# A decoder kernel on one core: the eight products of the rope tables move from GpSimd's queue to VectorE's

## The chip, the cores and the metric

One core of one Trainium2 chip runs the whole program. The metric is the device time of one execution in microseconds. Each variant is executed several times and the median is compared. One execution is also taken by the hardware profiler; all rows in this document come from such profiled executions.

## The reference

The program computes two decoder layers over a batch of 16 sequences of 64 tokens with 256 features (1024 tokens, eight tiles of 128 rows). What matters here, cut to its core:

```python
x = x + _L0_attn_ref(_layernorm(x), ...)             # 16 heads, no mask
x = x + _L0_xattn_ref(_layernorm(x), ctx, mask, ...) # cross attention
x = x + _L0_ffn_ref(_layernorm(x), ...)              # 32 experts, 4 per token
x = x + _L1_attn_ref(_layernorm(x), w_qkv, w_o)      # causal attention
x = x + _L1_xattn_ref(_layernorm(x), ctx, pos, ...)  # cross attention with rope
x = x + _L1_ffn_ref(_layernorm(x), ...)              # 64 experts, 8 per token

def _rope(x, pos):                                   # in _L1_xattn_ref
    freqs = pos * inv_freq                           # 64 frequencies
    emb = concatenate((freqs, freqs), axis=-1)
    return x * cos(emb) + _rotate_half(x) * sin(emb)

# q and k are normalised first: w * x * rsqrt(mean(x*x) + eps)
```

The norm weights `w` of queries and keys are per feature, so the kernel multiplies them into the tables of cosines and sines once. These multiplications are the eight products: (cosine or sine) x (key rows or query rows) x (first or second half of the head).

## The kernel before, in words

All activations stay in SBUF in the tile `x` (128 x 8 x 256). Every engine runs its own instruction stream in the order in which the code writes it, and the streams meet only at semaphores. There is no scheduler: the loops with `at(n, step)` are the order.

The stages follow each other: the first two attentions (tag `a0`), the 32 experts of the first layer (`moe_slots`), the causal attention (tag `a1`, the causal stage), then the cross attention with rope and the 64 experts (`attention_and_experts`). The expert outputs lie in DRAM in `slots_out`; they are brought back by indirect DMAs that GpSimd issues (`SlotRows.fetch`, four rows of 256 features per token, buffers for three tiles), and VectorE adds each of them, weighted, to `x` (`SlotRows.add`, four instructions per tile, L2184). These additions are the first work of the causal stage.

In the causal stage, VectorE does for tile n in this order: the masked keys (`k_mask`, L710), the normalisation of tile n+1 (`norm_b`, L700), the normalising of tile n-2's attention output (`o_norm`, L757 and L759), the additions of tile n+2 (L2184), the maximum of the scores (`soft`, L741 and L743), the residual of tile n-2 (L778) and the statistics of tile n+2 (`norm_a`, L691 to L695). ScalarE takes the exponentials (L387) after `soft`, and TensorE's score products (L555 and L563) of a tile wait for the exponentials and copies of the tile before. GpSimd, beside the fetches (L2175), computes the inverse root for each normalisation (`root`, L293).

The rope tables are made in steps spread over `moe_slots` (VectorE), then by ScalarE's sines (`sines`, L1022), and last by the eight products (`product`, L1035), each an elementwise product of two SBUF operands into SBUF. With 16 key columns and 8 query columns of 64 frequencies, a product has 1024 or 512 elements per partition. Each increments `made`; VectorE waits for `made` = 8 at the start of the cross attention.

## Time and profile before

| | us |
|---|---|
| median of three runs | 895.1 |
| the three runs | 895.1, 902.59, 893.3 |
| the profiled execution | 898.42 |
| its span | 896.6 |
| TensorE busy (share of the span) | 797.0 (89%) |
| VectorE busy | 665.6 (74%) |
| ScalarE busy | 546.4 (61%) |
| GpSimd busy | 303.3 (34%) |

The span is the stretch from the first to the last instruction that the profiler sees; 1.8 us lie around it. Shares of busy time are means over stages with different limits; the stage that the change touches lasts some 95 us, so it is read by itself below. In the rows PE is TensorE, PEld its weight load, DVE VectorE, ACT ScalarE, POOL GpSimd. Tile names in the rows are those of the buffer first placed there: `xraw` is where the rope tables lie, `red` holds the sines and cosines.

### The profile page before, as it was taken

The page shows a single profiled execution, that of the slowest core. Times are in us where ns is not written, and L with a number is a line of the kernel's source. Part 1 is how long each engine was busy: PE and PEld are TensorE (multiplying, and loading weights), DVE is VectorE, ACT ScalarE, POOL GpSimd, SP SyncE. Part 2 cuts the span into 40 slices and gives each one's busy share as a digit, 9 for nine tenths or more (in the row PEclk, how much of TensorE's full clock was granted, in tenths as well). Part 3 has the DMA queues.
Part 4 walks back from the last instruction along what each step waited for, and adds up shares of the span by engine and source line. Part 5 has one row for each costly group of instructions (what it writes and reads, how often), then busy time and mean ns, then how long its engine had stood idle before and what let it go on. Part 6 is the DMA issues. An engine that isn't in the chain of part 4 may idle for free.

```text
span 896.6 us, 16465 instructions
## 1 busy us (share of the span) xinstructions
PE 797.0 (89%) x5603; PEld 532.8 (59%) x5610; DVE 665.6 (74%) x1391; ACT 546.4 (61%) x1727; POOL 303.3 (34%) x265
## 2 busy tenths in 40 slices
PE   5987887769997488868999999999999999999997
PEld 4776775448785367625677777678644444444443
DVE  5757677869884689449999999897766666666665
ACT  3767566258776176736878777777544444554443
POOL 2113344640000866137545556460212222221120
PEclk9999899589999689979999999999999999999999
DMA  8980000148994221010000000001254444434331
GB/s 303 407 329 2 25 31 31 55 151 284 312 334 167 86 65 38 1 56 1 1 1 2 1 1 1 2 1 45 68 153 124 124 123 121 115 113 118 110 102 47
DMA packets 36336, 90.82 MB, mean 101 GB/s; under 512 B 6566, under 2 KB 9385, under 8 KB 35882
## 3 DMA queue, kind: packets, MB, share of 16 engines
q1 hardware_dynamic: 31898, 80.90, 27.6%
q0 software_dynamic: 3072, 8.30, 2.9%
q8 instruction: 39, 0.64, 0.3%
q10 hardware_dynamic: 1296, 0.73, 0.3%
q14 instruction: 31, 0.25, 0.1%
HBM read 67.71 MB, written 22.29 MB: 100 GB/s over the span
## 4 chain that ended last, share of the span: by engine, by line
PE 46%; DVE 6%; ACT 2%; POOL 1%; issue 1%; DMA 1%; DVEq 0%; SPq 0%; ACTq 0%
PE xpr L1712 9%; PE xps L1712 9%; PE xpr L1602 7%; PE xpo L1736 4%; PE xpt L1736 4%; PE xpo L1649 4%; PE xps L1617 3%; PE xpo L1639 3%; PE xpt L1659 2%; PE xpt L1625 1%; DVE xqr L1930 1%; POOL xsr L1259 1%; DVE xt L1916 1%; DVE xqr L1913 1%; DVE xmx L1935 0%
## 5 line engine op out<-in xcount | busy, mean ns | idle before, releaser
L1274 POOL TENSOR_TENSOR m1ws<-rows,m1ws 128x768 f16<-128x768 f32 x32 | 52.5, 1641 | 190.7 <-ACT rows L1556 167.4
L1423 ACT ACTIVATE xsq<-xt 128x512 f16<-128x512 f32 x64 | 40.3, 629 | 113.6 <-DVE xt L2016 111.8
L1712 PE MATMUL xpr<-red,m1ws 128*128 128x512 f16 x384 | 88.1, 379 | 0.2 <-DVE xt L2016 0.2
L1254 POOL TENSOR_TENSOR xqr<-xqr,xt 128x512 f32<-128x512 f32 x48 | 66.1, 1380 | 53.7 <-DVE xt L1916 53.2
L1712 PE MATMUL xps<-red,m1ws 128*128 128x512 f16 x360 | 82.6, 379 | 0.0
L2034 DVE TENSOR_TENSOR xsq<-xt,xsq 128x512 f16<-128x512 f32 x64 | 45.2, 706 | 43.5 <-ACT xsq L1423 43.4
L2175 POOL DMA_INDIRECT rows<-slots_out,slot x32 | 33.0, 1031 | 106.9 <-DMA slots_out<-rows 98.7
L1712 PEld LDWEIGHTS xpr<-red,m1ws 128*128 128x128 f16 x384 | 37.5, 98 | 45.1 <-issue 0.7
L1712 PEld LDWEIGHTS xps<-red,m1ws 128*128 128x128 f16 x360 | 35.2, 98 | 42.3
L1350 ACT ACTIVATE xsq<-xpr 128x128 f32<-128x128 f32 x192 | 50.5, 283 | 15.8 <-PE xpr L1602 15.6
L1602 PE MATMUL xpr<-xparts,xhs 128*128 128x512 f16 x192 | 49.9, 400 | 5.7 <-DVE xt L1916 4.1
L1259 POOL TENSOR_TENSOR xsr<-xsv,neghalf 128x16 f32<-128x16 f32 (+1 forms) x16 | 39.7, 2482 | 37.6 <-DVE xsv L1923 37.5
L1602 PE MATMUL xpr<-xparts,xkv 128*128 128x512 f16 x192 | 46.7, 379 | 2.6 <-DVE xt L1916 2.5
L1362 ACT ACTIVATE xE<-xps,xnb 128x128 f32<-128x128 f32 x128 | 45.6, 389 | 2.9 <-DVE xnb L1937 2.8
L1649 PE MATMUL xpo<-xwo,xOT 128*128 128x256 f16 x384 | 46.7, 273 | 0.0
L1930 DVE TENSOR_TENSOR xqr<-xqr,xsr 128x512 f32<-128x512 f32 x48 | 45.7, 966 | 1.0 <-POOL xsr L1259 1.0
L1736 PE MATMUL xpo<-xsq,m1ws 128*128 128x512 f16 x186 | 45.1, 379 | 0.2 <-DVE xsq L2034 0.2
L1736 PE MATMUL xpt<-xsq,m1ws 128*128 128x512 f16 x186 | 45.0, 379 | 0.0
L1649 PEld LDWEIGHTS xpo<-xwo,xOT 128*128 128x128 f16 x384 | 37.6, 98 | 6.5
L1350 ACT ACTIVATION_READ_ACCUMULATOR xsq<-xpr 128x1 f32 x192 | 41.1, 214 | 0.0
L2232 POOL DMA_INDIRECT slots_in<-m0h,slot x32 | 33.5, 1047 | 20.1 <-DVE slot L2395 13.1
L1617 PE MATMUL xps<-xKT,xQT 128*128 128x128 f32 x256 | 34.7, 280 | 2.8 <-ACT xE L1362 2.8
(331 smaller groups left out, 2082.9 us busy)
## 6 DMA issues: line engine op xcount, KB each, us to landing
rows<-in_m_w SPq DMA_DIRECT2D x33, 384.0 KB, 4.4
slots_in<-m0h SPq DMA_DIRECT2D x1, 8192.0 KB, 27.2
m0rg<-in_m_wgu SPq DMA_DIRECT2D x16, 512.0 KB, 6.1
rows<-slots_in SPq DMA_DIRECT2D x32, 256.0 KB, 4.0
slots_out<-rows SPq DMA_DIRECT2D x32, 256.0 KB, 3.3
turns<-wt_dram SPq DMA_DIRECT2D x20, 256.0 KB, 3.9
red<-wt_dram SPq DMA_DIRECT2D x20, 256.0 KB
ang<-wt_dram SPq DMA_DIRECT2D x18, 256.0 KB, 3.9
```

The source lines that it names most:

```text
L1254: pool.tensor_tensor(blk, blk, t2[:, k % 2, :, :], ALU.add).then_inc(add_ok, 1)
L1259: pool.tensor_tensor(sr[:, c], sv[:, c], neghalf[:, 0:1].to_broadcast([P, c.stop - c.start]), ALU.pow).then_inc(sr_ok, 1)
L1274: pool.tensor_tensor(split_of(p, u)[:, 1, :], raw[:, u, :], split_of(p, u)[:, 0, :], ALU.subtract).then_inc(prep_ok, 1)
L1350: ins = act.activation(sq[:, SQI[k] % 2, j, :], p_r[k % 2][:, j, :], ACT.Square, accum_out=ss[:, c:c + 1])
L1362: ins = act.activation(E[:, c, :], p_s[k % 2][:, i, :], ACT.Exp, bias=nb[:, c:c + 1], scale=XSCALE, accum_out=sm[:, c:c + 1])
L1602: ins = pe.matmul(p_r[k % 2][:, :, :].rearrange("p h d -> p (h d)"), lhs, rhs, start=(i == 0), stop=(i == 5))
L1617: ins = pe.matmul(p_s[k % 2][:, i, :], QT[:, b, h:h + 2, :].rearrange("p h q -> p (h q)"), KT[:, KVH * b + h // 4, :], start=True, stop=True)
L1649: ins = pe.matmul(p_o[u][:, 0:D], OT[:, so, h, :, :].rearrange("p b q -> p (b q)"), wo.of(sw, h), start=(h == 0 and sw + so == 0), stop=(h ...
L1712: ins = pe.matmul(bank, part(p, u, sw, c, which), hx[:, sh, c, CH * q:CH * q + CH], start=(i == 0), stop=(i == 5))
L1736: ins = pe.matmul(p_y[c][q][:, :], split_of(p, u)[:, sw, GU + P * c:GU + P * c + P], ap[:, k, sa, :], start=(first and i == 0), stop=False ...
L1930: dve.tensor_tensor(blk, blk, bcast(sr[:, 4 * i:4 * i + 4], 2, XD), ALU.mult).then_inc(scaled, 1)
L2034: dve.tensor_tensor(ap[:, k, 1, :], ac[:, k, :], ap[:, k, 0, :], ALU.subtract).then_inc(al_ok, 1)
```

## The change

The eight products leave GpSimd's stream in the causal stage. On VectorE, products 0 and 1 stand ahead of the first row addition of tile 0, products 2, 3 and 6 between the four additions of tile 0, products 4 and 5 behind the output normalising of tile 6, and product 7 behind that of tile 7. The numbers choose the table: 0 to 3 cosines, 4 to 7 sines; 2, 3, 6 and 7 are those of 512 elements.

```diff
@@ -315,14 +315,12 @@
                 root(0)
                 slots.fetch(pool, 1, 3)
                 slots.fetch(pool, 2, 0, 1)
-                slots.rope.product(pool, 2)
                 for n in range(1, NT):
                     if n + 1 < NT:
                         slots.fetch(pool, n + 1, 2, 3)
                     root(n)
                     if n + 2 < NT:
                         slots.fetch(pool, n + 2, 0, 1)
-                    slots.rope.product(pool, (2, 3, 6, 7, 0, 1, 4, 5)[n])
             else:
                 if route:
                     pool.wait_ge(zeroed, 3)
@@ -793,8 +791,17 @@
                     at(n, k_mask)
                     at(n + 1, norm_b)
                     at(n - 2, o_norm)
-                    if n + 2 < TILES:
+                    if n == -2:
+                        slots.rope.product(dve, 0)
+                        slots.rope.product(dve, 1)
+                        slots.add(dve, 0, 2, 3, 6)
+                    elif n + 2 < TILES:
                         slots.add(dve, n + 2)
+                    if n == TILES:
+                        slots.rope.product(dve, 4)
+                        slots.rope.product(dve, 5)
+                    if n == TILES + 1:
+                        slots.rope.product(dve, 7)
                     at(n, soft)
                     at(n - 2, residual)
                     at(n + 2, norm_a)
@@ -1021,7 +1028,7 @@
         act.wait_ge(self.step, 9 + 3)
         act.activation(self.red[:, :, :, :], self.red[:, :, :, :], ACT.Sin).then_inc(self.trig, 1)
 
-    def product(self, pool, i):
+    def product(self, dve, i):
 
         sine, which, half = i // 4, i // 2 % 2, i % 2
         r = (slice(0, B), slice(B, NTAB))[which]
@@ -1031,8 +1038,8 @@
             dst, w = self.tab_s, self.nw[:, which, 0:RH] if half else self.neg[:, which, :]
         else:
             dst, w = self.tab_c, self.nw[:, which, mine]
-        pool.wait_ge(self.trig, 1)
-        pool.tensor_tensor(dst[:, r, mine], self.red[:, 1 - sine, r, :], bcast(w, 1, n), ALU.mult).then_inc(self.made, 1)
+        dve.wait_ge(self.trig, 1)
+        dve.tensor_tensor(dst[:, r, mine], self.red[:, 1 - sine, r, :], bcast(w, 1, n), ALU.mult).then_inc(self.made, 1)
 
 
 SQI = {0: 0, 1: 1, 2: 2, 3: 3, 4: 4, 6: 5}
@@ -2176,10 +2183,12 @@
                                     bass.IndirectOffsetOnAxis(ap=self.slot[:, 0, n, k:k + 1], axis=0),
                                     bounds_check=SLOTS - 1, oob_is_err=False).then_inc(self.fetched[n % NROWS][k], 16)
 
-    def add(self, dve, n):
+    def add(self, dve, n, *between):
 
         xt = self.C["x"][:, n, :]
         for k in range(K0):
+            if 0 < k <= len(between):
+                self.rope.product(dve, between[k - 1])
             dve.wait_ge(self.fetched[n % NROWS][k], 16 * (n // NROWS + 1))
             dve.scalar_tensor_tensor(xt, self.rows[:, n % NROWS, k, :], self.w4[:, n, k:k + 1], xt, ALU.mult, ALU.add).then_inc(self.summed, 1)
             dve.wait_ge(self.summed, K0 * n + k + 1)
```

GpSimd, from the start of its part of the causal stage. Before:

```order
L2175 DMA rows<-slots_out,slot 128x256 x3
L293 TENSOR_TENSOR a1mv<-a1mv,neghalf 128x1
L2175 DMA rows<-slots_out,slot 128x256 x3
L1035 TENSOR_TENSOR xraw<-red,nw 128x8x64
L2175 DMA rows<-slots_out,slot 128x256 x2
L293 TENSOR_TENSOR a1mv<-a1mv,neghalf 128x1
L2175 DMA rows<-slots_out,slot 128x256 x2
L1035 TENSOR_TENSOR xraw<-red,nw 128x8x64
L2175 DMA rows<-slots_out,slot 128x256 x2
L293 TENSOR_TENSOR a1mv<-a1mv,neghalf 128x1
```

And now:

```order
L2182 DMA rows<-slots_out,slot 128x256 x3
L293 TENSOR_TENSOR a1mv<-a1mv,neghalf 128x1
L2182 DMA rows<-slots_out,slot 128x256 x5
L293 TENSOR_TENSOR a1mv<-a1mv,neghalf 128x1
L2182 DMA rows<-slots_out,slot 128x256 x4
L293 TENSOR_TENSOR a1mv<-a1mv,neghalf 128x1
L2182 DMA rows<-slots_out,slot 128x256 x4
```

The products (L1035) are gone from between the fetches, and nothing else has moved: the fetches up to the next root now follow each other.

VectorE, at the start of its part of the causal stage. Before:

```order
L2643 SCALAR_TENSOR_TENSOR c_wk<-m0ph,c_wq 128x256 x2
L683 UNCONDITIONAL_BRANCH
L2184 SCALAR_TENSOR_TENSOR x<-rows,w,x 128x256 x4
L691 BN_STATS a1st<-x 128x6
L693 BN_AGGR a1mv<-a1st 128x2
```

And now:

```order
L2652 SCALAR_TENSOR_TENSOR c_wk<-m0ph,c_wq 128x256 x2
L681 UNCONDITIONAL_BRANCH
L1042 TENSOR_TENSOR xraw<-red,nw 128x16x64 x2
L2193 SCALAR_TENSOR_TENSOR x<-rows,w,x 128x256
L1042 TENSOR_TENSOR xraw<-red,nw 128x8x64
L2193 SCALAR_TENSOR_TENSOR x<-rows,w,x 128x256
L1042 TENSOR_TENSOR xraw<-red,nw 128x8x64
L2193 SCALAR_TENSOR_TENSOR x<-rows,w,x 128x256
L1042 TENSOR_TENSOR xraw<-red,nwneg 128x8x64
L2193 SCALAR_TENSOR_TENSOR x<-rows,w,x 128x256
L689 BN_STATS a1st<-x 128x6
```

Two products stand ahead of the first addition and one behind each of the next three, and the statistics of tile 0 behind all of them.

VectorE, at the end of the causal stage. Before:

```order
L757 RECIPROCAL a1rs<-m0py 128x16
L759 TENSOR_TENSOR m0rd<-m0py,a1rs 128x256
L778 TENSOR_TENSOR x<-x,m0py 128x256
L757 RECIPROCAL a1rs<-m0py 128x16
L759 TENSOR_TENSOR m0rd<-m0py,a1rs 128x256
L778 TENSOR_TENSOR x<-x,m0py 128x256
```

And now:

```order
L755 RECIPROCAL a1rs<-m0py 128x16
L757 TENSOR_TENSOR m0rd<-m0py,a1rs 128x256
L1042 TENSOR_TENSOR xraw<-red,nwneg 128x16x64
L1042 TENSOR_TENSOR xraw<-red,nw 128x16x64
L776 TENSOR_TENSOR x<-x,m0py 128x256
L755 RECIPROCAL a1rs<-m0py 128x16
L757 TENSOR_TENSOR m0rd<-m0py,a1rs 128x256
L1042 TENSOR_TENSOR xraw<-red,nw 128x8x64
L776 TENSOR_TENSOR x<-x,m0py 128x256
```

Two products have come between the output normalising of tile 6 and its residual (L776, L778 before), and one ahead of the last residual.

## Rows read from the trace of the kernel before

**Rows 1.** Stretches: length, then busy of PE, PEld, DVE, ACT, POOL; granted clock.

```profile
334.50:343.90 9.40, 7.67 (x85) 6.23 (x86) 9.08 (x16) 6.53 (x26) 7.45 (x7) 1.00 0.23 68
343.90:353.10 9.20, 7.70 (x85) 6.24 (x86) 8.95 (x13) 6.23 (x25) 7.68 (x6) 1.00 0.15 47
353.10:361.20 8.10, 7.64 (x86) 6.21 (x86) 7.78 (x16) 6.30 (x25) 2.80 (x2) 1.00 0.00 1
361.20:368.90 7.70, 7.62 (x85) 6.21 (x86) 4.50 (x10) 6.00 (x24) 0.06 (x1) 1.00 0.01 2
```

**Rows 2.** Groups of instructions, 289 to 384 us: busy us, mean ns | idle before.

```profile
L2175 POOL DMA_INDIRECT rows<-slots_out,slot x32 | 33.0, 1031 | 106.9 <-DMA slots_out<-rows 98.7 <-issue 7.9 <-DVE x L2184 0.3
...
L2184 DVE SCALAR_TENSOR_TENSOR x<-rows,w,x 128x256 f32<-128x256 f32 x32 | 24.4, 763 | 13.1 <-DMA rows<-slots_out,slot 12.4
...
L700 DVE TENSOR_SCALAR m0h<-x,a1mv 128x256 f32<-128x256 f32 x8 | 8.3, 1040 | 0.8 <-POOL a1mv L293 0.8
```

**Rows 3.** Instructions in order of time: start us, us, what [idle before <-releaser].

```profile
333.70 4.59 DVE L2184 SCALAR_TENSOR_TENSOR x<-rows,w,x 128x256 f32<-128x256 f32 x4
...
335.11 2.38 POOL L1035 TENSOR_TENSOR xraw<-red,nw 128x1024 f32<-128x1024 f32 x1
...
338.33 1.22 DVE L741 TENSOR_REDUCE a1mx<-m0px 128x16 f32<-128x1024 f32 x1
...
343.93 0.38 PE L555 MATMUL m0px<-m0h,a1ident 128*128 128x512 bf16 x1 [0.62 <-ACT m0rg L372]
```

**Rows 4.** Instructions in order of time, one tile later.

```profile
349.97 1.28 DVE L710 TENSOR_TENSOR m0h<-m0ps,hmask 128x512 f32<-128x512 f32 x2
...
350.68 2.33 POOL L1035 TENSOR_TENSOR xraw<-red,nwneg 128x1024 f32<-128x1024 f32 x1
...
351.17 2.00 DVE L700 TENSOR_SCALAR m0h<-x,a1mv 128x256 f32<-128x256 f32 x1
...
353.71 2.04 DVE L2184 SCALAR_TENSOR_TENSOR x<-rows,w,x 128x256 f32<-128x256 f32 x4
```

**Rows 5.** Instructions in order of time, first tiles of the causal stage.

```profile
299.75 0.66 PE L492 MATMUL m0py<-ident,m0h 128*128 128x128 f32 x2 [14.08 <-DVE m0h L700]
...
302.78 1.28 POOL L1035 TENSOR_TENSOR xraw<-red,nw 128x512 f32<-128x512 f32 x1
...
306.82 0.38 PE L555 MATMUL m0px<-m0h,a1ident 128*128 128x512 bf16 x1 [2.16 <-DVE m0h L710]
...
307.23 0.47 DVE L700 TENSOR_SCALAR m0h<-x,a1mv 128x256 f32<-128x256 f32 x1 [0.77 <-POOL a1mv L293]
...
307.62 3.69 DVE L2184 SCALAR_TENSOR_TENSOR x<-rows,w,x 128x256 f32<-128x256 f32 x4
...
311.34 1.22 DVE L741 TENSOR_REDUCE a1mx<-m0px 128x16 f32<-128x1024 f32 x1
...
316.51 1.03 PE L555 MATMUL m0px<-m0h,a1ident 128*128 128x512 bf16 x2 [4.53 <-ACT m0rg L372]
```

**Rows 6.** Two stretches, columns as in the first group.

```profile
316.50:322.10 5.60, 5.58 (x31) 3.64 (x32) 3.97 (x6) 1.53 (x6) 3.88 (x5) 0.50 0.28 83
...
288.00:289.00 1.00, 0.00 (x0) 0.00 (x0) 0.00 (x0) 1.00 (x2) 0.00 (x0) 0.57 0.01 2
```

**Rows 7.** The page's costliest groups: VectorE, both inputs in SBUF.

```profile
L2034 DVE TENSOR_TENSOR xsq<-xt,xsq 128x512 f16<-128x512 f32 x64 | 45.2, 706 | 43.5 <-ACT xsq L1423 43.4
```

**Rows 8.** Instructions in order of time, where the products will stand.

```profile
286.19 2.75 ACT L1022 ACTIVATE red<-red 128x3072 f32<-128x3072 f32 x1
...
292.27 0.48 DVE L2184 SCALAR_TENSOR_TENSOR x<-rows,w,x 128x256 f32<-128x256 f32 x1 [7.79 <-DMA rows<-slots_out,slot]
...
293.65 0.48 DVE L2184 SCALAR_TENSOR_TENSOR x<-rows,w,x 128x256 f32<-128x256 f32 x1 [0.89 <-DMA rows<-slots_out,slot]
...
378.49 0.42 DVE L778 TENSOR_TENSOR x<-x,m0py 128x256 f32<-128x256 f32 x1 [3.56 <-PE m0py L614]
...
383.07 0.42 DVE L778 TENSOR_TENSOR x<-x,m0py 128x256 f32<-128x256 f32 x1 [2.13 <-PE m0py L614]
```

## The prediction, made before the change was run

> **What bounds the kernel now.** I read the page first (TensorE is busy 89% of the span), then the stretch that the diff touches: the second attention (tag `a1`, "the causal stage"), from its first row addition at 292.27 us to its last residual at 383.07 us [rows 8]. Everything behind it starts from its last residual and is not edited, so the change is worth what it moves that end, and no more. [rows 1] cuts the stage at the start of the score products of tiles 3 to 7, one tile a piece: 9.4, 9.2, 8.1 and 7.7 us. TensorE has 7.62 to 7.70 us of work in each; only the last piece is as long as that. In the first two VectorE is the full engine (9.08 of 9.40 and 8.95 of 9.20). So TensorE's floor is about 7.7 us a tile, and VectorE sets the pace above it.
>
> VectorE's own work is not that long. [rows 2] has the 32 row additions at 763 ns in the mean and the 8 normalisations (L700) at 1040 ns, while an addition with nothing beside it takes 0.48 us [rows 8] and four in a row 2.04 us [rows 4]. The excess is 24.4 − 8 × 2.04 = 8.1 us and 8.3 − 8 × 0.42 = 4.9 us (0.42 as the residual has it, which is as wide, [rows 8]; one normalisation in [rows 5] took 0.47), some 13 us in all, against 14.6 us of products on GpSimd. [rows 3] shows one hold and what it costs. Four additions start at 333.70 and take 4.59 us; GpSimd's 1024-wide product runs from 335.11 to 337.49. The maximum (L741), on which the exponentials wait, starts at 338.33 only, right behind the additions, and the next score products start at 343.93. In [rows 4] the normalisation that starts 0.5 us into a product takes 2.00 us and ends with the product, while L710, which reads PSUM and one SBUF operand, starts ahead of it and takes its usual 1.28 us for two.
>
> **The change, part by part.**
>
> *Products leave GpSimd.* Eight instructions: four of 512 elements (1.28 us, [rows 5]) and four of 1024 (2.38 us, [rows 3]), 14.6 us of GpSimd's queue. GpSimd is not full; what leaves with them is the hold on VectorE and the place in the queue ahead of fetches and roots. Three places pay:
>
> 1. *The first tiles.* The product at 302.78 stands ahead of two fetches and the root that the normalisation of tile 1 waits for (307.23, idle 0.77 for GpSimd, [rows 5]). Without it fetches and root come 1.28 us earlier; VectorE's own work ahead of it ends earlier too, as the addition at 303.06 was held. Then the four additions of tile 2 take 3.69 us; free they take 2.04, which is 1.65 less. Their last row was fetched 1.28 us earlier as well, so it is there. The maximum of tile 0 comes at 311.34 − 1.28 − 1.65 = 308.4 us. The score products of tile 0 start at 306.82 at the latest and are done by then. ScalarE's exponentials hang on the maximum and the score products of tile 1 (316.51) on them. **2.9 us earlier.**
> 2. *Scores of tile 1 to scores of tile 2.* TensorE is at half clock and busy for nearly all of it [rows 6], and the holds lie beside that. Without the clock: **0**.
> 3. *Scores of tile 3 to tile 6.* With no holds the piece falls to the floor: (9.4 + 9.2 + 8.1) − 3 × 7.7 = 3.6 us. VectorE then has 9.08 − 2.55 = 6.5 us (2.55 = 4.59 − 2.04) of work in a piece and is not the bound. GpSimd is busy 7.45 us there, 2.38 of them the product, so it is no bound either [rows 1, 3]. What is late next is TensorE, at 7.62 us of 7.70. I take **3.5 us**.
>
> *The clock.* TensorE stands still for 4.53 us ahead of the scores of tile 1 [rows 5]. Its granted clock falls from 2.4 to 1.2 GHz ahead of their restart and stays there from 316.5 to 322.1 (0.50, [rows 6]), so 5.6 us of work ran at half speed. At full speed this is 2.8 us less (half of 5.6). In the changed kernel TensorE's work ahead of the wait ends about 1 us earlier (at most the 1.28 of step 1) and the scores come 2.9 us earlier, so the idle is some 4.5 − 1.9 = 2.6 us. The level also fell at 288.1 (0.57 in that microsecond, [rows 6]), 2.5 us after TensorE's last work in the stage before, which ended at 299.75 − 14.08 = 285.67 [rows 5]. So it can still fall, but not as surely, and not ahead of the restart. Bounds 0 and 2.8 us; I take **0.5 us**, near the low end, by that second row.
>
> *Products come to VectorE.* No row of before has this product on VectorE. The nearest are a 512-element f32-in tensor_tensor with both inputs in SBUF, 706 ns [rows 7], and a 1024-element reduction, 1.22 us [rows 3]; I take 0.70 and 1.22. The upper bound is GpSimd's own 1.28 and 2.38 us, the lower the 0.64 us (1.28 for two, [rows 4]) of a product that reads PSUM.
> - Products 0 and 1 (1024 each) may start when the sines end, 286.19 + 2.75 = 288.94 [rows 8], and take 2.44 us: until 291.4. The first row arrives at 292.27, after 7.79 us of idle. Hidden, 0.9 us to spare.
> - Products 2, 3 and 6 (512 each) stand between the four additions of tile 0, the last three of which wait for their rows (0.89 us the one at 293.65, [rows 8]). 0.70 us fits, with some 0.1 to 0.2 us to spare.
> - Products 4 and 5 (1024 each, 2.44 us) stand behind the normalising of tile 6's output, ahead of a residual that waits 3.56 us for TensorE. Product 7 stands ahead of the last residual, which waits 2.13 us [rows 8]. Hidden.
> - The cross attention's VectorE waits for all eight; the last is done ahead of the last residual, so nothing new. ScalarE and TensorE wait for no product.
>
> Sum: 2.9 + 3.5 + 0.5 = **6.9 us**, all on the path, as nothing behind the stage has an own start. From the profiled execution (898.4 us, span 896.6): 891.5 us. That execution is 3.3 us over the median of the three runs, so the median should go from 895.1 to **888.2 us**.
>
> **The rivals.**
>
> *A. The clock stays up* (the level does not fall at the shorter idle). 2.9 + 3.5 + 2.8 = 9.2 us: 885.9. For it: the idle is 1.9 us shorter. Against: the fall at 288.1. Chance 0.2.
>
> *B. Products hold the fetches.* The five early products run beside back-to-back fetches, and the front of the stage hangs on these. The 32 fetches of before took 33.0 us, 1.03 in the mean [rows 2], with additions beside many of them, so all holds so far come to about 1 us over 1.00 each: the low end is nothing. Full holds would be 2.0 us (the two long ones) + 3 × 0.7 = 4.1 us. Then 6.9 − 4.1 = 2.8 us are left: 892.3. Against it: that mean of 1.03. Chance 0.12. The Trainium skill, in "SBUF — State Buffer", under "SBUF: two separate sides", calls the pair of ports that VectorE and GpSimd share an exclusive lock: the first to start keeps it for its whole instruction, and a VectorE instruction with two SBUF inputs is in the contest against a GpSimd instruction that reads SBUF. The trace agrees where the product holds the additions (4.59 us against 2.04). By that rule the moved products may hold a fetch, which reads its indices from SBUF.
>
> *C. The holds stay.* Some held instructions began before the product did, inside a fetch; if the fetches hold VectorE, only the queue place is won: 1.3 us, 893.8. Against: the additions between the first fetches took 0.48 us [rows 8], and the hold in [rows 4] began inside a product. Chance 0.05.
>
> *D. Slower: the products stretch on VectorE.* Place: around the first additions, and ahead of tile 6's residual. If each takes f times my 0.70 and 1.22 us, the additions of tile 0 end at 288.94 + 2.44 f + 2.10 f + 4 × 0.48 instead of 296.8 (293.65 + 2 × 1.33 + 0.48), and the tail adds 2.44 f − 3.56. At GpSimd's own durations this loses 8.6 − 5.9 = 2.7 and 4.8 − 3.6 = 1.2 us, still 3.0 us faster. The gain is gone at f = 2.35 (1.6 and 2.9 us); at f = 4, 12.2 us are lost in front, 6.2 and 0.7 in the tail, against 6.9 won: 907.3. For it: the holds between these two engines reached 2.55 us, and these products stand among back-to-back fetches. Against: [rows 4] has four additions unheld, and the additions between the first fetches took 0.48 us [rows 8]. Chance 0.03.
>
> **How the numbers follow.** Forecast 0.6, with its own range 886.5 to 890; A 0.2, B 0.12, C 0.05, D 0.03. The three runs of before spread from 893.3 to 902.6, so a median of such runs is itself uncertain by 2 to 3 us, which I add on both sides. The range is 883.5 to 893.8: it takes in A, B and C and leaves out D and the scatter's ends. A measurement of this kernel tells about 1% (9.0 us) from no change: under 886.1 counts as faster. A mostly lands there (0.12 of its 0.2) and the forecast's lower edge by scatter (0.17 of 0.6): 0.29. Slower 0.03. Within 1%: 0.68.
>
> **What the profile of the changed kernel would show.** The additions of tiles 1 to 7 at 2.04 us for four and L700's successor at 0.41 us everywhere; the maximum of tile 0 16.2 us behind the first addition, not 19.1; pieces between score products at 7.7 to 7.8 us from tile 2 on; products on VectorE at 0.7 and 1.2 us, with no new wait behind them; fetches still at 1.03 us in the mean; the end of the stage 6.5 to 9.5 us earlier. The prediction fails in step 3 if a piece stays above 8 us (look for what ended VectorE's or TensorE's wait), in step 1 if fetches are spread, and in the clock term if the granted clock stays at 1.0 through the stage or falls for longer.

## The result

The change makes the kernel a little faster: 891.05 us median against 893.76 us, 19 executions each; the ratio is 0.9953 with a 95% interval of 0.9935 to 0.9972, so 4.2 us (2.5 to 5.8). The ratio goes by all executions, whose means are 894.2 and 890.3 us; the medians alone are 2.7 us apart. The forecast was 6.9 us. The time is inside the range of 883.5 to 893.8, and within the 1% that had the largest chance; the gain is smaller than forecast.

The page of the changed kernel, its first lines (busy us, share of the span, instructions):

```profile
span 894.2 us, 16465 instructions
## 1 busy us (share of the span) xinstructions
PE 798.7 (89%) x5603; PEld 532.8 (60%) x5610; DVE 660.2 (74%) x1399; ACT 547.0 (61%) x1727; POOL 290.7 (33%) x257
```

GpSimd has lost 12.6 us of work (303.3 to 290.7), and VectorE, which took eight instructions over, has 5.4 us less of it (665.6 to 660.2): more was waiting in its instructions than the products cost it. The groups of the causal stage, 289 to 384 us, say where (busy us, mean ns | idle before):

```profile
L2182 POOL DMA_INDIRECT rows<-slots_out,slot x32 | 34.8, 1089 | 108.6 <-DMA slots_out<-rows 99.8 <-issue 8.4 <-DVE x L2193 0.3
...
L2193 DVE SCALAR_TENSOR_TENSOR x<-rows,w,x 128x256 f32<-128x256 f32 x32 | 15.6, 486 | 5.1 <-DMA rows<-slots_out,slot 4.3
...
L698 DVE TENSOR_SCALAR m0h<-x,a1mv 128x256 f32<-128x256 f32 x8 | 3.3, 413 | 0.2
```

Against [rows 2]: an addition has gone from 763 to 486 ns, a normalisation from 1040 to 413; 8.8 + 5.0 = 13.8 us of holds are gone. But a fetch has gone from 1031 to 1089 ns in the mean, 1.8 us in all: 0.8 of it the first fetch, the rest mostly six later ones of 1.22 to 1.26 us beside additions. The pieces between the score products of tiles 3 to 7, as in [rows 1]:

```profile
332.80:340.60 7.80, 7.64 (x86) 6.21 (x86) 6.48 (x16) 6.38 (x25) 5.14 (x6) 1.00 0.25 71
340.60:348.40 7.80, 7.67 (x86) 6.21 (x86) 6.48 (x16) 6.38 (x25) 3.43 (x4) 1.00 0.21 63
348.40:356.10 7.70, 7.59 (x85) 6.21 (x86) 5.79 (x14) 6.28 (x25) 0.54 (x1) 1.00 0.00 1
356.10:363.90 7.80, 7.64 (x86) 6.21 (x86) 3.70 (x7) 6.38 (x25) 0.00 (x0) 1.00 0.01 2
```

All are 7.7 to 7.8 us (they were 9.4, 9.2, 8.1 and 7.7), TensorE is full in each, and VectorE has 6.48 us of work where it had 9.08. This part was forecast to within 0.1 us. The front of the stage was not. In order of time:

```profile
287.59 2.75 ACT L1029 ACTIVATE red<-red 128x3072 f32<-128x3072 f32 x1
...
290.45 2.36 DVE L1042 TENSOR_TENSOR xraw<-red,nw 128x1024 f32<-128x1024 f32 x2 [4.57 <-ACT red L1029]
290.72 1.88 POOL L2182 DMA_INDIRECT rows<-slots_out,slot  x1 [99.84 <-DMA slots_out<-rows]
...
294.50 0.48 DVE L2193 SCALAR_TENSOR_TENSOR x<-rows,w,x 128x256 f32<-128x256 f32 x1 [1.69 <-DMA rows<-slots_out,slot]
295.02 0.69 DVE L1042 TENSOR_TENSOR xraw<-red,nw 128x512 f32<-128x512 f32 x1
...
308.67 0.63 PE L553 MATMUL m0px<-m0h,a1ident 128*128 128x512 bf16 x1 [1.88 <-DVE m0h L708]
...
311.36 1.23 DVE L739 TENSOR_REDUCE a1mx<-m0px 128x16 f32<-128x1024 f32 x1 [0.62 <-PE m0px L561]
```

Products 0 and 1 start at 290.45, the first fetch 0.27 us behind them, and it takes 1.88 us where it took 1.05 before. The first product ends at 291.67, 0.95 us after the fetch began; the fetch ends 0.93 us behind that. The first addition comes 4.16 us behind the sines' end (290.34), not 3.33 as before [rows 8]. The maximum of tile 0 now waits for TensorE (0.62 us), whose score products run at half clock. VectorE in the tail:

```profile
369.81 1.22 DVE L1042 TENSOR_TENSOR xraw<-red,nwneg 128x1024 f32<-128x1024 f32 x1
370.94 1.22 DVE L1042 TENSOR_TENSOR xraw<-red,nw 128x1024 f32<-128x1024 f32 x1
373.45 0.42 DVE L776 TENSOR_TENSOR x<-x,m0py 128x256 f32<-128x256 f32 x1 [1.29 <-PE m0py L612]
...
375.82 0.68 DVE L1042 TENSOR_TENSOR xraw<-red,nw 128x512 f32<-128x512 f32 x1
378.97 0.42 DVE L776 TENSOR_TENSOR x<-x,m0py 128x256 f32<-128x256 f32 x1 [2.47 <-PE m0py L612]
```

The products of the tail are hidden: both residuals still wait for TensorE behind them.

**A yardstick for all that follows.** The part of the program ahead of the sines is edited by nobody, yet the sines end anywhere from 285.0 to 293.0 us in the fourteen profiles of this study. So places in the stage are given in us behind the sines' end, read from the start of the instruction (the last residual: its end). "Behind the stage" is the time from there to the last instruction of the program. The runs of the kernels are compared by their ratio to the kernel before, timed beside them.

| kernel | first addition | scores of tile 1 | scores of tile 2 | scores 2 to 7 | last residual | behind the stage | ratio (95% interval) |
|---|---|---|---|---|---|---|---|
| before | 3.33 | 27.57 | 37.74 | 42.26 | 94.55 | 513.1 | 1 |
| before, second profile | 3.48 | 27.58 | 37.52 | 42.27 | 94.56 | 511.3 |  |
| changed | 4.16 | 26.94 | 34.72 | 38.83 | 89.05 | 514.8 | 0.9953 (0.9935 to 0.9972) |
| changed, second profile | 4.13 | 25.57 | 34.69 | 38.84 | 88.33 | 512.6 |  |
| no products | 3.41 | 24.81 | 34.21 | 38.84 | 87.61 | 511.3 | 0.9934 (0.9911 to 0.9956) |
| products 0 and 1 late | 3.36 | 25.69 | 34.71 | 38.75 | 88.02 | 514.3 | 0.9960 (0.9933 to 0.9986) |
| only 512 moved | 3.44 | 24.89 | 34.29 | 42.26 | 91.12 | 512.2 | 0.9968 (0.9939 to 0.9996) |
| only 1024 moved | 4.16 | 28.34 | 37.52 | 38.84 | 91.77 | 514.7 | 0.9986 (0.9962 to 1.0011) |
| memsets on GpSimd | 3.25 | 25.62 | 33.39 | 38.75 | 86.69 | 511.3 | 0.9927 (0.9902 to 0.9952) |
| all on GpSimd, at the end | 3.20 | 24.60 | 32.14 | 38.75 | 86.46 | 514.2 | 0.9960 (0.9943 to 0.9977) |
| four products in front | 4.65 | 26.68 | 35.80 | 38.83 | 89.42 | 512.8 |  |
| before, matmuls in the idle time | 3.59 | 28.00 | 35.75 | 42.26 | 92.56 | 514.2 | 1.0011 (0.9992 to 1.0030) |
| changed, matmuls in the idle time | 4.06 | 26.90 | 34.68 | 38.82 | 88.07 | 514.2 | 0.9945 (0.9923 to 0.9967) |
| products late, matmuls | 3.54 | 25.03 | 32.80 | 38.84 | 86.20 | 511.4 | 0.9965 (0.9940 to 0.9990) |

### The profile page after: what moved, and what is told of

Its sections match the earlier page's. It is cut to its first block, busy times and chain, and to the rows that moved or that the text cites. A ratio compares the mean times of both kernels' runs of the same rounds, so it can differ in the third digit from the quotient of the medians.

```text
span 894.2 us, 16465 instructions
## 1 busy us (share of the span) xinstructions
PE 798.7 (89%) x5603; PEld 532.8 (60%) x5610; DVE 660.2 (74%) x1399; ACT 547.0 (61%) x1727; POOL 290.7 (33%) x257
## 4 chain that ended last, share of the span: by engine, by line
PE 46%; DVE 6%; ACT 2%; issue 1%; POOL 1%; DMA 1%; DVEq 0%; SPq 0%; ACTq 0%
PE xpr L1719 9%; PE xps L1719 9%; PE xpr L1609 7%; PE xpo L1743 4%; PE xpt L1743 4%; PE xpo L1656 4%; PE xps L1624 3%; PE xpo L1646 3%; PE xpt L1666 2%; PE xpt L1632 1%; DVE xqr L1937 1%; POOL xsr L1266 1%; DVE xt L1923 1%; DVE xqr L1920 1%; DVE xmx L1942 0%
## 5 line engine op out<-in xcount | busy, mean ns | idle before, releaser
L2182 POOL DMA_INDIRECT rows<-slots_out,slot x32 | 34.8, 1089 | 108.6 <-DMA slots_out<-rows 99.8
L1719 PEld LDWEIGHTS xpr<-red,m1ws 128*128 128x128 f16 x384 | 37.5, 98 | 45.2 <-issue 0.8
L1266 POOL TENSOR_TENSOR xsr<-xsv,neghalf 128x16 f32<-128x16 f32 (+1 forms) x16 | 39.7, 2483 | 37.8 <-DVE xsv L1930 37.7
L2241 POOL DMA_INDIRECT slots_in<-m0h,slot x32 | 33.5, 1046 | 20.2 <-DVE slot L2404 13.2
## 6 DMA issues: line engine op xcount, KB each, us to landing
slots_in<-m0h SPq DMA_DIRECT2D x1, 8192.0 KB, 26.9
```

Of the source, the lines that this page charges most:

```text
L1266: pool.tensor_tensor(sr[:, c], sv[:, c], neghalf[:, 0:1].to_broadcast([P, c.stop - c.start]), ALU.pow).then_inc(sr_ok, 1)
L1719: ins = pe.matmul(bank, part(p, u, sw, c, which), hx[:, sh, c, CH * q:CH * q + CH], start=(i == 0), stop=(i == 5))
```

## The experiments

**Leaving the products out.** All calls of `product` and the wait for `made` are removed.

```diff
-                slots.rope.product(pool, 2)
...
-                    slots.rope.product(pool, (2, 3, 6, 7, 0, 1, 4, 5)[n])
...
-            dve.wait_ge(C["rope"].made, 8)
```

> The kernel before with all eight products and the wait for them left out (the rope tables then hold other data, so the cross attention's numbers are not the reference's). Theory 1 (holds and the first fetch): VectorE's holds are gone as in the changed kernel, and in addition the first fetch takes 1.0 us and not the 1.88 us of the changed kernel; it gains about 5.0 us against before, 0.8 more than the change's 4.2 (ratio 0.994). Rival 2 (the products cost VectorE more than the first fetch, in gaps that were thought to be free): it gains 6 us or more (0.993 or less). Rival 3 (products on VectorE are wholly hidden, the first fetch's length has another cause): the first fetch takes 1.9 us here too, and the ratio is 0.995 as for the change.

Measured: 0.9934, 5.9 us faster than before. In order of time:

```profile
287.30 1.05 POOL L2172 DMA_INDIRECT rows<-slots_out,slot  x1 [97.83 <-DMA slots_out<-rows]
...
290.24 0.48 DVE L2181 SCALAR_TENSOR_TENSOR x<-rows,w,x 128x256 f32<-128x256 f32 x1 [7.88 <-DMA rows<-slots_out,slot]
```

The first fetch takes 1.05 us again, so rival 3 is out. The time does not choose between theory 1 (5.0 us) and rival 2 (6 us or more), as the interval is 3.9 to 8.0 us. The traces speak against rival 2: with products 2, 3 and 6 between the additions (the kernel with only the 512-element products moved, below) the scores of tile 2 come at 34.29 us, without any product at 34.21. With no products at all, this kernel is an estimate of what any placing of them can give; the change reaches 4.2 us.

**Products 0 and 1 late.** They go from the front to the middle of the stage; the rest is as in the changed kernel.

```diff
-                        slots.rope.product(dve, 0)
-                        slots.rope.product(dve, 1)
...
+                    if n == 6:
+                        slots.rope.product(dve, 0)
+                    if n == 7:
+                        slots.rope.product(dve, 1)
```

> The changed kernel with products 0 and 1 taken from ahead of the first addition and put behind the output normalisings of tiles 4 and 5 (n = 6 and 7), ahead of maxima for which VectorE waits 2.1 and 2.7 us. Theory 1: the first fetch takes 1.0 us, the first addition starts 3.3 us behind the sines' end (4.2 in the changed kernel), the additions of tile 0 again wait for their rows by 0.1 to 0.2 us each behind a product, pieces of the stage stay at 7.8 us; 0.8 us faster than the change, 5.0 faster than before (0.994). Rival 3 (the first fetch's 1.88 us is not the products' doing): it stays at 1.9 us and the time is the change's (0.995).

```profile
288.59 1.05 POOL L2184 DMA_INDIRECT rows<-slots_out,slot  x1 [99.24 <-DMA slots_out<-rows]
...
291.46 0.48 DVE L2195 SCALAR_TENSOR_TENSOR x<-rows,w,x 128x256 f32<-128x256 f32 x1 [7.82 <-DMA rows<-slots_out,slot]
291.98 0.69 DVE L1044 TENSOR_TENSOR xraw<-red,nw 128x512 f32<-128x512 f32 x1
...
292.82 0.48 DVE L2195 SCALAR_TENSOR_TENSOR x<-rows,w,x 128x256 f32<-128x256 f32 x1 [0.15 <-DMA rows<-slots_out,slot]
```

Up to the first additions the trace is as theory 1 says: the fetch is free, the first addition is back at 3.36 us, and the addition behind a product still waits 0.15 us for its row. Behind them the lead is lost: the scores of tile 2 come at 34.71 us, as in the changed kernel, though the front is the same program as that of the next experiment, where they come at 34.29. The granted clock was low until 20.2 us behind the sines' end here and until 15.3 us there. The time did not follow either: 0.9960 is no better than the change's 0.9953, and the interval (1.3 to 6.0 us) holds theory 1 (5.0) and rival 3 (4.2) alike. So the hold on the first fetch is shown, as 0.75 us on the first addition; that it costs the whole program as much is not.

**Half of the change: the products of 512 elements.** Products 2, 3, 6 and 7 on VectorE, the others on GpSimd at their old places. The edit is against the changed kernel.

```diff
+                    if n >= 4:
+                        slots.rope.product(pool, (0, 1, 4, 5)[n - 4])
...
-                        slots.rope.product(dve, 0)
-                        slots.rope.product(dve, 1)
...
-                    if n == TILES:
-                        slots.rope.product(dve, 4)
-                        slots.rope.product(dve, 5)
```

> Half of the change: the four products of 512 elements on VectorE (2, 3 and 6 between the additions of tile 0, 7 in the tail), those of 1024 on GpSimd at their old places (tiles 4 to 7). Theory 1 (holds): the additions of tile 2 take 2.04 us for four, the maximum of tile 0 comes some 2.9 us earlier after the sines' end (less where TensorE is at half clock there), the pieces with 1024-wide products stay at 9.2 to 9.4 us; gain 2 to 3 us against before (0.997). Rival 4 (the gain is all in the steady pieces): gain under 1 us.

Two pieces between score products, columns as in the first group of rows:

```profile
328.40:337.80 9.40, 7.65 (x85) 6.24 (x86) 9.08 (x16) 6.54 (x26) 7.45 (x7) 1.00 0.21 64
337.80:347.00 9.20, 7.70 (x85) 6.23 (x86) 8.95 (x13) 6.29 (x25) 7.64 (x6) 1.00 0.15 47
```

These are the pieces of before, VectorE's 9.08 and 8.95 us included. The front has all its gain: scores of tile 2 at 34.29. Measured 0.9968, 2.9 us, as theory 1 has it; rival 4 (under 1 us) lies just inside the interval (0.4 to 5.5 us) and is ruled out by the front's 3.4 us in the trace.

**The other half: the products of 1024 elements.** Products 0, 1, 4 and 5 on VectorE, the others on GpSimd; again against the changed kernel.

```diff
+                slots.rope.product(pool, 2)
...
+                    if n < 4:
+                        slots.rope.product(pool, (2, 3, 6, 7)[n])
...
-                        slots.add(dve, 0, 2, 3, 6)
+                        slots.add(dve, 0)
...
-                    if n == TILES + 1:
-                        slots.rope.product(dve, 7)
```

> The other half: the four products of 1024 elements on VectorE (0 and 1 ahead of the first addition, 4 and 5 in the tail), those of 512 on GpSimd at their old places. Theory 1: the first fetch is held (1.9 us), the front is as late as before or 0.8 us later, the additions of tile 2 take 3.5 us and more, all pieces from tile 3 on are 7.8 us: gain 3.5 - 0.8 = 2.7 us (0.997). Rival 4 (all of it in the steady pieces): gain 4 us (0.9955). The two halves' gains add up to the whole change's 4.2 us plus at most 0.8.

```profile
293.44 1.78 POOL L2183 DMA_INDIRECT rows<-slots_out,slot  x1 [100.29 <-DMA slots_out<-rows]
...
312.40 3.69 DVE L2194 SCALAR_TENSOR_TENSOR x<-rows,w,x 128x256 f32<-128x256 f32 x4
...
314.52 1.28 POOL L1043 TENSOR_TENSOR xraw<-red,nw 128x512 f32<-128x512 f32 x1
```

The first fetch is held (1.78 us), the four additions of tile 2 take the 3.69 us of [rows 5], and the later pieces are all 7.8 us. The halves add up to within some 0.6 us: front 3.4 + 0.2 us and steady pieces 0 + 3.4 us, against 3.0 and 3.4 in the changed kernel. Measured 1.3 us (−1.0 to 3.4), under the 2.7 expected and with that inside the interval; rival 4's 4 us is outside it.

**Write-only instructions in the products' place.** Each product on GpSimd becomes two memsets of its output; the queue places stay.

```diff
-                    slots.rope.product(pool, (2, 3, 6, 7, 0, 1, 4, 5)[n])
+                    slots.rope.blank(pool, (2, 3, 6, 7, 0, 1, 4, 5)[n])
...
+        pool.memset(dst[:, r, mine], 0.0).then_inc(self.made, 1)
...
+        pool.wait_ge(self.made, 2 * self.blanks - 1)
+        pool.memset(dst[:, r, mine], 0.0).then_inc(self.made, 1)
```

> The kernel before with each product on GpSimd replaced, in its place, by two memsets of the product's own output (write only, nothing read from SBUF; the products are left out, so the rope tables are zero). GpSimd's queue places stay, about 1.1 us for a 512-element product and 2.0 us for one of 1024. Theory 1a (the hold on the additions comes from GpSimd reading SBUF): four additions take 2.04 us everywhere, pieces from tile 2 on are 7.8 us, normalisations may still be held; the gain comes close to that of leaving the products out (ratio 0.994 to 0.995). Rival 1b (any GpSimd instruction on SBUF holds VectorE for its whole length): four additions beside two memsets of 1024 take about 4 us, pieces 9 us, ratio 0.999.

```profile
333.18 2.04 DVE L2196 SCALAR_TENSOR_TENSOR x<-rows,w,x 128x256 f32<-128x256 f32 x4
...
334.52 0.97 POOL L1031 MEMSET xraw<- 128x1024 f32 x1
...
335.55 0.96 POOL L1034 MEMSET xraw<- 128x1024 f32 x1
```

Four additions with a 1024-wide memset inside take 2.04 us; with a product inside they took 4.59 [rows 3]. GpSimd is busy 6.8 to 7.0 us of these pieces (7.45 and 7.68 with the products, [rows 1]), and the pieces are 7.75 us long. The ratio is that of no products at all, within the intervals. So rival 1b is out, and with it the queue place as a cause in the steady pieces: what holds the additions is that GpSimd reads SBUF. This is the rule that the Trainium skill states in "SBUF — State Buffer", under "Who interferes with whom": a VectorE instruction with two SBUF inputs contends with a GpSimd instruction that reads SBUF, and not with one that only writes it. The traces agree, with 4.59 against 2.04 us.

**All products on GpSimd, behind its last root.** The engine stays, only the place moves.

```diff
-                slots.rope.product(pool, 2)
...
-                    slots.rope.product(pool, (2, 3, 6, 7, 0, 1, 4, 5)[n])
+                for i in (2, 3, 6, 7, 0, 1, 4, 5):
+                    slots.rope.product(pool, i)
```

> The eight products stay on GpSimd, but all behind its last inverse root of the causal stage, where no fetch is left and VectorE has no more additions. Theory 1 (what costs is whom a product holds, not the engine that runs it): additions 2.04 us for four, first fetch 1.05 us, pieces 7.8 us, the one normalisation left (tile 7) held by up to 2.4 us where VectorE has as much to spare; 14.6 us of products end some 10 us ahead of the stage's end. Gain as without any product: about 5.9 us (0.993 to 0.994), 1 to 2 us better than the change. Rival 5 (the gain comes from taking the work off GpSimd): slower than the change, the held tail shows as late maxima or residuals, ratio 0.997 and up.

```profile
347.62 0.54 POOL L293 TENSOR_TENSOR a1mv<-a1mv,neghalf 128x1 f32<-128x1 f32 x1 [7.19 <-DVE a1mv L695]
348.14 2.54 POOL L1035 TENSOR_TENSOR xraw<-red,nw 128x512 f32<-128x512 f32 x2
...
348.65 0.91 DVE L700 TENSOR_SCALAR m0h<-x,a1mv 128x256 f32<-128x256 f32 x1
...
360.80 1.62 DVE L743 TENSOR_SCALAR a1nb<-a1mx 128x16 f32<-128x16 f32 x1
```

The products run from 348.14 to 362.38 us and end 11 us ahead of the stage's last residual. They hold one normalisation (0.91 us), at a place with time to spare, and one scaling of 16 elements (1.62 us, 0.17 when free). The exponentials of tile 7 wait for that scaling, and it is not free: from the scores of tile 7 to the last residual it takes 15.57 us, against 14.57 without products. Still the stage ends at 86.46 us, 8.1 us earlier than before and earlier than in the changed kernel. The time again gives less than the trace: 0.9960, 3.6 us (2.1 to 5.1). Theory 1 expected 5.9 and misses the interval; rival 5 (slower than the change, ratio 0.997 and up) is out by the stage in the trace, while the interval alone reaches to 0.9977. The work need not leave GpSimd: away from the additions it costs no more there, as far as the intervals tell.

**All four long products in front.**

```diff
-                        slots.rope.product(dve, 0)
-                        slots.rope.product(dve, 1)
+                        for i in (0, 1, 4, 5):
+                            slots.rope.product(dve, i)
...
-                    if n == TILES:
-                        slots.rope.product(dve, 4)
-                        slots.rope.product(dve, 5)
```

> The changed kernel with all four 1024-element products (0, 1, 4, 5: 4.9 us) ahead of the first addition. Theory 1 (a product holds a fetch until the product in flight ends, as a fetch reads its indices from SBUF): the first fetch takes about 1.8 us as in the changed kernel, the second is held too, by up to 1 us, and VectorE comes to the first addition at 4.9 us behind the sines' end (4.16 in the changed kernel). Rival 6 (VectorE holds GpSimd as long as its products follow each other without a gap): the first fetch is held until about 4.9 us, so it takes 4 to 5 us and the first addition starts 7 us or later.

```profile
289.97 2.36 DVE L1039 TENSOR_TENSOR xraw<-red,nw 128x1024 f32<-128x1024 f32 x2 [4.57 <-ACT red L1026]
290.33 1.79 POOL L2179 DMA_INDIRECT rows<-slots_out,slot  x1 [97.95 <-DMA slots_out<-rows]
292.25 1.22 DVE L1039 TENSOR_TENSOR xraw<-red,nwneg 128x1024 f32<-128x1024 f32 x1
292.43 1.92 POOL L2179 DMA_INDIRECT rows<-slots_out,slot  x1 [0.31 <-issue]
293.39 1.22 DVE L1039 TENSOR_TENSOR xraw<-red,nw 128x1024 f32<-128x1024 f32 x1
...
294.66 1.22 POOL L2179 DMA_INDIRECT rows<-slots_out,slot  x1 [0.30 <-issue]
```

The products follow each other without a gap, and yet the first two fetches take 1.8 and 1.9 us: each ends 0.9 us behind the end of the product in flight (291.19 and 293.47), not behind the end of the row of products, and the first addition starts 4.65 us behind the sines' end, not 7. Rival 6 is out. This kernel was executed only once.

**Two more profiles, of the kernel before and of the changed one**, unedited.

> The kernel before, profiled once more, to see how much its stage depends on when the granted clock falls. Theory 1: scores of tile 2 to scores of tile 7 take 42.3 us again (7.8, 9.5, 9.2, 8.1, 7.8), the front (sines' end to scores of tile 2) varies between 35 and 38 us with the length of the stretch at 1.2 GHz, and the stage's end with it (91.5 to 94.6 us).

> The changed kernel, profiled once more. Theory 1: scores of tile 2 to tile 7 take 38.8 us again, the first fetch 1.6 to 1.9 us; the front varies between 33.5 and 36 us with the granted clock and the stage ends 88 to 90 us behind the sines' end.

```profile
285.74 2.36 DVE L1042 TENSOR_TENSOR xraw<-red,nw 128x1024 f32<-128x1024 f32 x2 [4.57 <-ACT red L1029]
285.93 1.96 POOL L2182 DMA_INDIRECT rows<-slots_out,slot  x1 [99.23 <-DMA slots_out<-rows]
```

The first fetch of the changed kernel is held again, for 1.96 us. The steady pieces repeat to 0.01 us in both kernels. The stage is 6.2 us shorter in this pair (94.56 against 88.33) and 5.5 in the first; the difference between the pairs is in the tail (from the scores of tile 7 on 14.55 and 14.78 us in the two of before, 15.50 and 14.79 in the two of the changed kernel). The expected spread of the front did not show at the scores of tile 2 (37.5 and 37.7 us before, 34.7 in both of the changed kernel), but it did one tile earlier: the scores of tile 1 are at 26.94 and 25.57 us in the two of the changed kernel.

**Matmuls in TensorE's idle time**, to take the clock out of the comparison. Nobody reads their results.

```diff
+                warm(p_q, 14)
                 pe.wait_ge(ready, 1)
...
+                    if n == -2:
+                        warm(p_o, 3)
+                    if n == -1:
+                        warm(p_o, 4)        # 2 in the changed kernel
                     at(n + 2, scores)
```

> The kernel before with idle-time matmuls on TensorE that nobody reads (14 at the start of the causal stage's stream, 3 ahead of the scores of tile 0, 4 ahead of those of tile 1), so that the granted clock stays at 2.4 GHz through the front. With the two clock levels out of the way, the schedule of before is seen: scores of tile 1 about 27 us behind the sines' end, those of tile 2 some 8 us later (10.2 before), so 3 to 4 us faster than before (0.996). If the clock in the front decided nothing, the time is that of before.

> The changed kernel with the same idle-time matmuls (14, 3 and 2). Theory 1: against the kernel before with them it is faster by 2.9 (front) less 0.8 (held first fetch) plus 3.5 (steady pieces) = 5.6 us; the clock then adds nothing to the difference. Against before: 9 us faster (0.990). Rival (the change's gain is partly the clock's luck in the front): the difference to the kernel before with matmuls is under 3 us.

> Products 0 and 1 late (behind the output normalisings of tiles 4 and 5) and the idle-time matmuls together. Theory 1: the first fetch is free, so 0.8 us faster than the changed kernel with matmuls: about 10 us faster than before (0.989). If the held fetch costs nothing on the path: the same as that kernel.

Half of this worked. TensorE's stream in the changed kernel with them, and the clock over two stretches:

```profile
289.47 10.03 PE L617 MATMUL m0ps<-a_wk,ident 128*128 128x512 f32 x23
303.97 0.66 PE L490 MATMUL m0py<-ident,m0h 128*128 128x128 f32 x2 [4.46 <-DVE m0h L707]
```

```profile
297.00:303.00 6.00, 2.50 (x6) 0.76 (x4) 5.28 (x11) 0.00 (x0) 4.75 (x6) 1.00 0.32 99
303.50:310.00 6.50, 5.56 (x20) 4.54 (x21) 4.13 (x10) 0.77 (x2) 5.26 (x6) 0.50 0.31 93
```

The 14 matmuls end too early, TensorE is idle for 4.46 us, and the level is at 0.50 when its first real work comes. The three ahead of the scores of tile 0 then ran at half clock and stood in the way: these scores are at 19.6 us in both kernels, 17.9 before. From the scores of tile 1 on the clock is at 1.0 in both, and the changed kernel is 1.1 us ahead: its scores of tile 1 come at 26.9 us against 28.0, those of tile 2 at 34.68 against 35.75. Without these matmuls it was 2.8 us ahead at tile 2. So at tile 2 the trace has half of the 2.1 us (2.9 less 0.8) that theory 1 expects of the front, but with the scores of tile 0 held up in both kernels this is no clean comparison; the stages end 4.5 us apart. Between the two kernels the ratio is 0.9945 / 1.0011 = 0.9934, 5.9 us, close to the 5.6 of theory 1; the rival (under 3 us) is not excluded by much, as each ratio is known to 0.2%. The kernel before did not get faster by its matmuls (3 to 4 us were expected), the changed one with them is 4.9 us faster than before (9 were expected), and late products with matmuls (0.9965) are no better than the change, though the stage ends earliest of all there, at 86.20 us.

## Why the prediction was right, and where it was not

*What bounds the stage* was right. With the holds gone the steady pieces fall to TensorE's floor of 7.77 us, and step 3, 3.5 us, measured 3.43 in both pairs of profiles. That products on GpSimd cause the holds is shown by the halves (each removes its own holds and no others) and by the memsets.

*Step 1* was to bring the scores of tile 1 2.9 us earlier, and they came 0.6 and 2.0 us earlier in the two pairs of profiles. In the five kernels with no long product in front (and no matmuls) it is 1.9 to 3.0 us, so the forecast is at the upper end of what the removal gives, and the changed kernel gives part of it back. That the scores of tile 2 come 3.0 and 2.8 us earlier is partly luck: 2.4 and 0.8 us of it are won between the scores of tiles 1 and 2, where the sum had 0, and that is the clock.

*Products come to VectorE* is the step that failed. Their lengths were right (1.22 and 0.69 us), and the tail's three are hidden. But "hidden, 0.9 us to spare" for products 0 and 1 looked at VectorE's idle time only. They reach the fetch on whose landing that idle time ends: 1.64 to 1.96 us for the first fetch in the five profiles with them in front, 1.05 in every profile without. In the changed kernel the first addition starts 0.75 us later by it (4.16 against 3.41 us). Rival B named this mechanism and had bounds of 0 to 4.1 us; the forecast took 0, from a mean of 1.03 us that hid it. Of the 32 fetches of before only three began beside an addition with more than 0.2 us to go; two of these took 1.11 and 1.23 us, the third 1.00. The products between the additions held nothing measurable.

*The clock*, 0.5 us with bounds 0 and 2.8. From the scores of tile 1 to those of tile 2 it takes 7.5 to 7.8 us in the six profiles where the granted clock is at 1.0 all along (the kernel before with matmuls among them, 7.75), 9.0 to 9.4 in the six where it is low for some 3 us of it, and 9.9 and 10.2 in the two of before, low for 5.2 and 5.8. So the low level costs the kernel before 2.2 to 2.4 us there, not 2.8, and the step's "without the clock: 0" holds. The changed kernel won 2.4 us there in one profile and 0.8 in the other: the level falls in other places from one execution to the next. In the first profile of the changed kernel it was low from the stage's start to 312.1 us and so in the scores of tile 0, and not in those of tile 1:

```profile
292.00:312.00 20.00, 7.61 (x37) 5.00 (x38) 13.95 (x30) 0.89 (x3) 15.94 (x17) 0.50 0.32 92
```

The last tile's projection, in the changed kernel and in the kernel before:

```profile
376.87 2.06 PE L612 MATMUL m0py<-a_wo,m0rs 128*128 128x256 f32 x4 [0.47 <-ACT m0rs L413]
...
381.90 1.13 PE L614 MATMUL m0py<-a_wo,m0rs 128*128 128x256 f32 x4 [0.47 <-ACT m0rs L415]
```

The level fell again at 376.9 us, with this projection, which took 0.93 us longer, and this is the tail's loss: from the scores of tile 7 to the last residual 15.5 us, 14.55 in the kernel before, where the level fell at 383.7, behind it. In the second pair it fell behind the stage in both kernels, and the tails are equal (14.78 and 14.79). Rival A's 2.8 us needs scores of tile 1 at full clock and no loss elsewhere; the kernel with all products at the end of GpSimd's queue was at full clock from 16 us behind the sines' end on, and its scores of tile 2 came at 32.1 us.

*The sum.* In the two pairs of profiles the stage is 3.0 + 3.4 − 0.95 = 5.5 and 2.8 + 3.4 − 0 = 6.2 us shorter. The executions give 4.2 (2.5 to 5.8). The forecast of 6.9 is outside that. The mis-sized terms are the held fetch, taken as 0 and measured at 0.75 us on the first addition, and step 1 itself; the clock's term of 0.5 was 2.4 − 0.95 and 0.8 us in the two pairs, where the profiles let it be read.

One more premise missed: that what stands behind the last residual "is not edited, so the change is worth what it moves that end, and no more". From the last residual to the last instruction the changed kernel takes 1.7 and 1.2 us more than the kernel before (514.8 against 513.1, 512.6 against 511.3). The last 10 us of before and of the changed kernel, clock in the third column from the end:

```profile
886.60:896.60 10.00, 4.04 (x24) 2.41 (x24) 4.65 (x11) 2.80 (x5) 0.00 (x0) 0.96 0.32 105
...
884.20:894.20 10.00, 4.89 (x22) 3.08 (x20) 3.62 (x10) 2.80 (x5) 0.00 (x0) 0.74 0.32 105
```

In the second pair it is 1.00 and 0.75. Up to there the changed kernel is 0.5 us behind in the first pair and 0.1 in the second; the last 1.2 us come with this fall in both. From the sines' end to the end of the program the changed kernel is 3.8 and 5.0 us ahead, which agrees with the 4.2 of the executions. Whether the change itself brings this last fall of the clock is not shown: it is absent in both profiles of before, but there in the kernel before with matmuls, and absent in three of the variants.

*What stays open.* In each of the ten timed kernels the stage got shorter by more than the time did, by 0.5 to 5.3 us (8.1 against 3.6 for the products at the end of GpSimd's queue, 8.4 against 3.1 for late products with matmuls). For one part the profiles show the place: behind the stage it took 511.3 to 514.8 us. In seven of the fourteen profiles the granted clock also fell for a short stretch at 569 to 580 us, and these are the seven of 513.1 us and more; in the kernel before the two profiles are the same to 0.01 us up to that fall, and 1.7 us apart behind it. So one profile does not tell what a kernel takes in most of its executions, and for the two kernels named the difference stays unexplained. For the same reason no order among the variants at 0.993 to 0.996 is shown, and none of them is shown to beat the change.

## What to carry to other kernels

A long instruction is not free because its own engine is idle. Where two engines hold each other's instructions on SBUF, as VectorE and GpSimd do here, ask what the other one does in that time, in both directions, and by instruction (here a product held additions on VectorE from GpSimd, and a fetch on GpSimd from VectorE). Put such work where the other engine has slack; moving it to the other engine is only one way to get there. And check the sum against the floor of the next engine before counting a hold as gain: 13.8 us of holds went, and the stage became 5.5 to 6.2 us shorter.

## What was not expected of the hardware

- A fetch issued by GpSimd is held by a VectorE product with two SBUF inputs until that product ends, and slips in between two products that follow each other without a gap (1.79 and 1.92 us with four in a row). In all five profiles with products 0 and 1 in front the first fetch ends 0.92 to 0.93 us behind the end of product 0, however long it had waited (0.72 to 1.03 us). Additions do the same: in the changed kernel six later fetches began beside additions with 0.34 to 0.39 us to go, took 1.22 to 1.26 us, and ended 0.87 to 0.89 us behind the addition's end. The Trainium skill, in "SBUF — State Buffer", "Who interferes with whom", infers that such a product takes only the read side of what the two engines share and that the issue of a DMA by GpSimd needs the write side. The traces differ: 1.64 to 1.96 us for the fetch behind the start of products 0 and 1, 1.05 without them. The fetch also reads its row numbers from SBUF; whether that is what waits, no run here tells.
- A held instruction can be one that started first. In the kernel before:

```profile
316.54 1.91 DVE L2184 SCALAR_TENSOR_TENSOR x<-rows,w,x 128x256 f32<-128x256 f32 x1
...
316.88 1.28 POOL L1035 TENSOR_TENSOR xraw<-red,nwneg 128x512 f32<-128x512 f32 x1
```

  The addition began 0.34 us ahead of the product by the records, 0.14 us before its usual end, and ended 0.29 us after it.
- Write-only memsets on GpSimd held no addition, though with its fetches it was busy for up to 7.0 us of a 7.8 us piece.
- The level of TensorE's clock fell at 376.9 us in one profile with TensorE at work on its last tiles in short pieces, and at 383.7 us, in idle time, in another. The tails of the two are 15.5 and 14.55 us long.
